# State scan: its input in three bfloat16 parts on 96 rows, spread in one pass; units prepared in another order

## Chip, cores and metric

One core of one Trainium2 chip. The metric is the device time of one execution in microseconds (us). Engines by the names of the profile: PE is TensorE (PEld its weight loads), DVE is VectorE, ACT is ScalarE, POOL is GpSimd, SP is SyncE, which here only issues DMAs.

## What is computed

A block of three layers on x (4, 1024, 128): an attention layer, a mixture-of-experts layer, a state-space (Mamba) layer, and the experts again. The change touches the state-space layer only, all in float32:

```python
xz = x @ W_in;  x_e, z = split(xz)
xc = silu(causal_conv4(x_e) + conv_b)
delta_r, B, C = split(xc @ W_x)
delta = softplus(delta_r @ W_dt + b_dt)
deltaA = exp(delta[..., None] * A)                 # A = -exp(A_log), 256 channels x 16 states
deltaB_x = delta[..., None] * B[:, :, None, :] * xc[..., None]
H = scan over time of  h = deltaA * h + deltaB_x
y = einsum('bldn,bln->bld', H, C) + xc * D
out = (y * silu(z)) @ W_out
```

In front of it x is the sum of three buffers that the expert layer left, normalised; behind it x is added again.

## The kernel before

The stages run one after the other, each in a block of its own. `scan` is the fifth; it lies between the two expert layers and has 4 batches of 1024 time steps.

**Items.** 256 channels x 16 states are 4096 independent scans of a batch. They are cut into 32 items of 128 rows (8 channels x 16 states) and 1024 columns, 128 items in all. Item t passes through the engines so:

- SP, `widen`: a DMA reads 8 rows of delta from DRAM into the 128 rows of `wide`, each row 16 times (ring of 4).
- ACT, `make_decay` (L2200): exp(wide * A) into `decay` (ring of 3).
- PE, `spread_u` (L2163): u = delta * xc, 8 rows of it, is brought to 128 rows by a matmul with a 0/1 matrix, into `ps_u` (ring of 2). Its two halves of 512 columns are a float32 matmul each, on different groups of 32 rows of the array; for that the second half is kept turned by 64 rows (`u1`, written by two DMAs from `ulate` in `turn_u`, L2267).
- DVE, `scan_item`: `ps_u` times B (L2207), then the scan (L2212) into `h` (ring of 3).
- POOL, `weigh` (L2223): h times C into `hc` (ring of 7).
- PE, `sum_states` (L2179): after every four items the 16 states are summed into `ps_y`; for the first group of 128 channels the skip term (L2174) goes ahead. DVE `finish` (L2230) multiplies by silu(z), PE `project_out` (L2190) and DVE `add_x` (L2237) end the batch.

**Units.** What the items of a batch need is prepared for two units of 512 time steps (k = 0, 1) while the items of the batch before run: sum, statistics and normalisation (POOL, DVE, ACT), `turn` (transpose), `conv0`, `conv1`, `z0`, `z1`, `silu`, `dr`, `b`, `c`, `dt0`, `dt1` (matmuls of PE, copies by ACT), `soft` (Abs, Exp, Ln on ACT), `delta` (DVE L2114), `u` (POOL L2150). The unit's matmuls share two PSUM banks `ps_m` in the order of `TURNS`: a matmul waits until the copy (or `add_x`) has emptied the bank two turns before.

**Order.** It is written out by hand. Every engine runs through t = 0..127; at item t it first does its part of the items, then the parts that its table (`PE_AT`, `ACT_AT`, `DVE_AT`, `POOL_AT`, `SP_AT`) lists for step s = t mod 32. PE at step t does `spread_u(t + 1)`, then `sum_states` if four items are due, then the listed parts; ACT does `make_decay(t + 2)` first, SP `widen(t + 4)` last. Each queue is in order, so a part that waits holds up all that stands behind it. `spread_u(t + 1)` waits for scan t - 1, `make_decay(t)` for scan t - 3, scan t for `weigh(t - 3)`. The batch before the first has no items: its parts run in a prologue (`phase` -1), in which unit 1 follows unit 0 by 8 steps; SP issues the first `widen` at its end.

Of the kernel before, what the change touches and what calls it, by code (L numbers as in the profile page):

```python
# [1899 lines left out]


def at_step(table, phase, s):

# [4 lines left out]

# [594 lines left out]
```

## Time and profile before

| | |
|---|---|
| time, median of 3 runs | 2120.41 us (2117.32 to 2122.75) |
| profiled execution: time / span | 2112.2 / 2110.4 us |
| mean granted TensorE clock of the span | 0.81 of full speed |
| busy, whole span: PE / DVE / ACT / POOL | 1544.2 / 1259.0 / 810.7 / 816.1 us |
| scan stage: prologue, until the first item's multiplication on DVE | 1140.6 to 1228.9 us |
| scan stage: items | 1228.9 to 1789.1 us |

A row of the order of time gives start, duration, engine (SPq is SP's DMA issue), line, operation, output and inputs, a count if several were merged, and in brackets the idle time of the engine just before it and what ended it. Matmul durations overlap, so a row's start and its follower's start tell more than its length. A float32 matmul of 512 columns stands in the trace as two MATMUL rows. The clock is 1.2 or 2.4 GHz at any moment; a stretch shows a mean of the two as a share of 2.4 GHz.

### The profile page before, as it was taken

To read this page: it belongs to the slowest core of one execution; us is meant where nothing else is said; L and a number is where in the kernel's file an instruction comes from. 1 tells how busy PE (TensorE), PEld (TensorE's weight loads), DVE (VectorE), ACT (ScalarE), POOL (GpSimd) and SP (SyncE) were. 2 spreads that over 40 slices of the span, in tenths; PEclk is the share of its full clock that TensorE was granted. 3 is DMA by queue.
4 is the path that set the end of the run, shared out by engine and by line. 5 is a ranking of instruction groups with operands and counts; after the bars stand their busy time and mean duration, and the time that the engine had idled before them with its cause. 6 is when DMAs were issued, how large, how long until landed. Compare 5 with 4: busy or idle time off the path is not lost. (4 is left out here: it accounts for less than half of the span.)

```text
span 2110.4 us, 32705 instructions
## 1 busy us (share of the span) xinstructions
PE 1544.2 (73%) x9743; PEld 799.8 (38%) x9744; DVE 1259.0 (60%) x2318; ACT 810.7 (38%) x1132; POOL 816.1 (39%) x752
## 2 busy tenths in 40 slices
PE   3369999999996689474893748687688666463992
PEld 1123343433441477343793212132132111242892
DVE  4466777777780465354341058788787998263332
ACT  3304665656565000021452535535445432120551
POOL 3301111111112100175465046556565666374562
PEclk9657998989998687797996858778687676786996
DMA  4621111111102663433332065465565753533335
GB/s 136 205 79 37 44 45 48 41 55 39 53 5 30 120 103 68 125 108 88 84 92 82 30 159 150 121 169 140 129 150 135 169 159 80 147 101 106 94 92 140
DMA packets 228212, 208.80 MB, mean 99 GB/s; under 512 B 65791, under 2 KB 196834, under 8 KB 225762
## 3 DMA queue, kind: packets, MB, share of 16 engines
q1 hardware_dynamic: 208238, 179.67, 33.5%
q0 software_dynamic: 9216, 19.02, 2.7%
q10 hardware_dynamic: 10624, 8.39, 1.4%
q8 instruction: 75, 1.23, 0.3%
q14 instruction: 59, 0.48, 0.1%
HBM read 147.36 MB, written 57.08 MB: 97 GB/s over the span
## 5 line engine op out<-in xcount | busy, mean ns | idle before, releaser
L674 DVE TENSOR_REDUCE attn_nm<-attn_ps_rows 128x1 f32<-128x512 f32 (+3 forms) x608 | 369.1, 656 | 100.2 <-PE attn_ps_rows L613 79.0
L761 ACT ACTIVATE attn_prob<-attn_ps_cols 128x1024 f32<-128x1024 f32 (+1 forms) x320 | 290.8, 939 | 263.3 <-PE attn_ps_cols L645 261.5
L2223 POOL TENSOR_TENSOR ssm_hc<-ssm_h,ssm_cb 128x1024 f32<-128x1024 f32 x128 | 300.9, 2353 | 225.6 <-DVE ssm_h L2212 151.0
L2212 DVE TENSOR_TENSOR_SCAN ssm_h<-ssm_decay,ssm_ps_u 128x1024 f32<-128x1024 f32 x128 | 292.7, 2287 | 19.8 <-ACT ssm_decay L2200 3.3
L2163 PE MATMUL ssm_ps_u<-ssm_ufirst,ssm_spread 32*128 32x512 f32 x256 | 183.4, 844 | 150.6 <-DVE ssm_h L2212 135.6
L608 PE MATMUL attn_ps_rows<-attn_ks,attn_qs 72*128 72x512 bf16 (+3 forms) x768 | 236.3, 358 | 41.8 <-DMA attn_qs<-parts_dram 35.0
L787 POOL TENSOR_SCALAR_AFFINE_SELECT attn_prob<-attn_prob 128x512 f32<-128x512 f32 x128 | 81.2, 635 | 462.5 <-ACT attn_prob L761 462.5
L2200 ACT ACTIVATE ssm_decay<-ssm_wide,ssm_aneg 128x1024 f32<-128x1024 f32 x128 | 145.8, 1144 | 175.8 <-DVE ssm_h L2212 113.6
L645 PE MATMUL attn_ps_cols<-attn_qs,attn_ks 75*128 75x512 bf16 (+3 forms) x768 | 198.2, 338 | 11.7 <-DMA attn_qs<-attn_nrows 6.0
L2207 DVE TENSOR_TENSOR ssm_ps_u<-ssm_ps_u,ssm_bb 128x1024 f32<-128x1024 f32 x128 | 155.4, 1214 | 67.4 <-PE ssm_ps_u L2163 67.4
L2163 PE MATMUL ssm_ps_u<-ssm_usecond,ssm_spread 32*128 32x512 f32 x256 | 183.6, 845 | 0.0
L664 PE MATMUL attn_ps_o<-attn_prob,attn_vw 128*32 128x512 f32 (+3 forms) x1536 | 171.1, 519 | 0.2 <-POOL attn_prob L787 0.2
L2163 PEld LDWEIGHTS ssm_ps_u<-ssm_ufirst,ssm_spread 32*128 32x128 f32 x256 | 45.7, 233 | 268.1 <-DVE ssm_h L2212 208.8
L608 PEld LDWEIGHTS attn_ps_rows<-attn_ks,attn_qs 72*128 72x128 bf16 x768 | 72.6, 102 | 161.2 <-DVE attn_nm L674 91.5
L1055 DVE TENSOR_TENSOR mem_am<-mem_ps_a,const_strict 128x512 f32<-128x512 f32 x128 | 79.4, 683 | 63.6 <-PE mem_ps_a L980 63.6
L1811 POOL DMA_INDIRECT ey_dram<-ffn2e_out,ffn2e_x x80 | 76.5, 957 | 68.2 <-ACT ffn2e_out L1786 55.6
L645 PEld LDWEIGHTS attn_ps_cols<-attn_qs,attn_ks 75*128 75x128 bf16 x768 | 67.4, 101 | 92.8 <-ACT attn_prob L761 40.4
L1811 POOL DMA_INDIRECT ey_dram<-ffn1e_out,ffn1e_x x80 | 76.6, 958 | 60.8 <-ACT ffn1e_out L1786 48.2
L2179 PE MATMUL ssm_ps_y<-ssm_hc,ssm_gather 128*32 128x512 f32 x512 | 87.5, 818 | 6.4 <-POOL ssm_hc L2223 6.4
L613 PE MATMUL attn_ps_rows<-const_mask_rows,const_identb 128*128 128x128 bf16 x512 | 91.3, 231 | 0.0
L1761 PE MATMUL ffn1e_ps_h<-ffn1e_xT,ffn1e_w 128*128 128x256 f32 x320 | 77.7, 387 | 0.9 <-ACT ffn1e_xT L1798 0.9
L1761 PE MATMUL ffn2e_ps_h<-ffn2e_xT,ffn2e_w 128*128 128x256 f32 x320 | 77.1, 385 | 0.9 <-ACT ffn2e_xT L1798 0.9
(308 smaller groups left out, 2461.8 us busy)
## 6 DMA issues: line engine op xcount, KB each, us to landing
ssm_wide<-delta_dram SPq DMA_DIRECT2D x128, 512.0 KB, 5.8
attn_ks<-parts_dram SPq DMA_DIRECT2D x48, 192.0 KB
attn_qs<-parts_dram SPq DMA_DIRECT2D x48, 192.0 KB
parts_dram<-proj_parts SPq DMA_DIRECT2D x8, 768.0 KB, 3.8
ffn1e_x<-ex_dram SPq DMA_DIRECT2D x40, 130.0 KB, 2.3
ffn2e_x<-ex_dram SPq DMA_DIRECT2D x40, 130.0 KB, 2.3
fT_dram<-proj_f ACTq DMA_DIRECT2D x8, 512.0 KB, 3.8
ffn_w<-in_L_ffn_ew_dram SPq DMA_DIRECT2D x4, 1024.0 KB, 8.8
```

The lines of the kernel that those rows point to most:

```text
L608: done = nc.tensor.matmul(out[:, x * w:(x + 1) * w], qs[k][0:KROWS, h, blk * P:(blk + 1) * P], ks[k][0:KROWS, h, half * QW:half * QW + w], ...
L645: done = nc.tensor.matmul(out[:, x, 0:w], ks[k][:, h, j * P:(j + 1) * P], qs[k][:, h, at:at + w], start=True, stop=True, skip_group_check= ...
L664: done = nc.tensor.matmul(ps_o[32 * h:32 * h + 32, at - ch * QW:at - ch * QW + w], vw[k % 2][:, j, h, :], prob[u % RING][:, h, 0:w], start ...
L674: nc.vector.tensor_reduce(to, ps_rows[bank][:, 0:len(heads) * w].rearrange("p (h w) -> p h w", w=w), AX.X, ALU.max, negate=True).then_inc( ...
L761: nc.scalar.activation(prob[u % RING][:, heads[0]:heads[-1] + 1, 0:w], ps_cols[s % 2][:].rearrange("p b (x q) -> p (b x) q", x=len(heads) ...
L1761: done = nc.tensor.matmul(ps_h[n][z][:, h, :], w12[z][:, n * HIDDEN + h * P:n * HIDDEN + (h + 1) * P], xT[z][:], start=True, stop=True)
L1811: nc.gpsimd.indirect_dma_start(dram["ey"], bass.IndirectOffsetOnAxis(ap=x[q][:, j, TOKEN:TOKEN + 1].bitcast(I32), axis=0), out[q % OUTS][: ...
L2163: done = nc.tensor.matmul(ps_u[t % 2][:, at:at + UNIT], spread[rows, j].rearrange("p n c -> p (n c)"), u[rows, ch, :], start=True, stop=True)
L2200: nc.scalar.activation(decay[t % DECAY_RING][:], wide[t % WIDE_RING][:], ACT.Exp, scale=aneg[:, at:at + 1]).then_inc(decay_ready, 1)
L2207: nc.vector.tensor_tensor(ps_u[t % 2][:], ps_u[t % 2][:], bb[b % 2][:], ALU.mult).then_inc(dbx_done, 1)
L2212: nc.vector.tensor_tensor_scan(h[t % H_RING][:], decay[t % DECAY_RING][:], ps_u[t % 2][:], 0.0, ALU.mult, ALU.add).then_inc(scan_done, 1)
L2223: nc.gpsimd.tensor_tensor(hc[t % HC_RING][:], h[t % H_RING][:], cb[b % 2][:], ALU.mult).then_inc(hc_done, 1)
```

## The change

u is split into three bfloat16 parts whose sum is u: `high` (a copy to bfloat16, ACT), `rest` (POOL), `middle` (ACT), `low` (POOL). `stack_u` copies them with 12 DMAs for each unit (3 parts x 4 groups of 32 rows) into `stack`, 96 rows = 3 parts x 32 channels. `spread` is a bfloat16 0/1 matrix of 96 rows, so that a half of an item takes one bfloat16 matmul, whose sum adds the parts up. `turn_u`, `u1` and `ulate` go. The unit's temporaries share `work` (unit 1 of the first batch uses two slots of `hc`), `finish` writes over silu(z) in place, `hc` has 6 slots for 7. The tables are rewritten, and in the prologue unit 1 follows unit 0 by one step. The work space brings new waits: `conv` for `low` of the unit before, `dt` for its own `silu`, `high` for the landing of the stack copies of the unit before.

```diff
-WIDE_RING, DECAY_RING, H_RING, HC_RING = 4, 3, 3, 7
+WIDE_RING, DECAY_RING, H_RING, HC_RING = 4, 3, 3, 6
 SUM_LAG = 2
-EARLIER = 8
-
-
-PE_AT = {3: [("out", 0)], 4: [("out", 1), ("turn", 0)], 5: [("conv0", 0)], 6: [("conv1", 0)], 7: [("z0", 0), ("z1", 0)],
-         9: [("dr", 0), ("b", 0)], 10: [("c", 0), ("dt0", 0), ("dt1", 0)],
-         15: [("turn", 1)], 16: [("conv0", 1)], 17: [("conv1", 1)], 18: [("z0", 1), ("z1", 1)],
-         20: [("dr", 1), ("b", 1)], 21: [("c", 1), ("dt0", 1), ("dt1", 1)]}
-ACT_AT = {3: [("norm", 0)], 4: [("turn", 0)], 5: [("conv0", 0)], 6: [("conv1", 0)], 7: [("z0", 0), ("z1", 0)], 8: [("silu", 0)],
-          9: [("dr", 0), ("b", 0)], 10: [("c", 0), ("dt0", 0), ("dt1", 0)], 11: [("soft", 0)],
-          14: [("norm", 1)], 15: [("turn", 1)], 16: [("conv0", 1)], 17: [("conv1", 1)], 18: [("z0", 1), ("z1", 1)], 19: [("silu", 1)],
-          20: [("dr", 1), ("b", 1)], 21: [("c", 1), ("dt0", 1), ("dt1", 1)], 22: [("soft", 1)]}
-DVE_AT = {1: [("stats", 0)], 2: [("finish", 1)], 4: [("out", 0)], 5: [("out", 1)], 12: [("stats", 1), ("delta", 0)],
-          18: [("finish", 0)], 23: [("delta", 1)]}
-POOL_AT = {0: [("sum", 0)], 2: [("rstd", 0)], 11: [("sum", 1)], 13: [("rstd", 1), ("u", 0)], 24: [("u", 1)]}
-SP_AT = {1: [("keep", 0), ("residual", 0), ("residual", 1)], 8: [("load", 1)], 6: [("store", 0), ("store", 1)],
-         12: [("keep", 1)], 13: [("delta", 0)], 15: [("load", 2)], 24: [("delta", 1)], 25: [("turned", 1)]}
+SROWS_U = PARTS * 32
+COPIES = PARTS * QUADS * 16
+
+
+PE_AT = {3: [("out", 0), ("turn", 0)], 4: [("out", 1), ("conv0", 0), ("conv1", 0)], 5: [("z0", 0), ("z1", 0)],
+         7: [("dr", 0), ("b", 0)], 8: [("c", 0), ("dt0", 0), ("dt1", 0)],
+         12: [("turn", 1)], 13: [("conv0", 1)], 14: [("conv1", 1)], 15: [("z0", 1), ("z1", 1)],
+         17: [("dr", 1), ("b", 1)], 18: [("c", 1), ("dt0", 1), ("dt1", 1)]}
+ACT_AT = {2: [("norm", 0)], 3: [("turn", 0)], 4: [("conv0", 0), ("conv1", 0)], 5: [("z0", 0), ("z1", 0)], 6: [("silu", 0)],
+          7: [("dr", 0), ("b", 0)], 8: [("c", 0), ("dt0", 0), ("dt1", 0)], 9: [("soft", 0)], 11: [("high", 0)], 12: [("middle", 0)],
+          10: [("norm", 1)], 13: [("turn", 1), ("conv0", 1)], 14: [("conv1", 1)], 15: [("z0", 1), ("z1", 1)], 16: [("silu", 1)],
+          17: [("dr", 1), ("b", 1)], 18: [("c", 1), ("dt0", 1), ("dt1", 1)], 19: [("soft", 1)], 21: [("high", 1)], 23: [("middle", 1)]}
+DVE_AT = {1: [("stats", 0)], 2: [("finish", 1)], 4: [("out", 0)], 5: [("out", 1)], 7: [("stats", 1)], 10: [("delta", 0)],
+          18: [("finish", 0)], 20: [("delta", 1)]}
+POOL_AT = {0: [("sum", 0)], 1: [("rstd", 0)], 6: [("sum", 1)], 8: [("rstd", 1)], 10: [("u", 0)], 11: [("rest", 0)], 12: [("low", 0)],
+           20: [("u", 1)], 22: [("rest", 1)], 24: [("low", 1)]}
+SP_AT = {1: [("keep", 0), ("residual", 0), ("residual", 1)], 3: [("load", 1)], 6: [("store", 0), ("store", 1)],
+         8: [("keep", 1), ("load", 2)], 11: [("delta", 0)], 13: [("stack", 0)], 21: [("delta", 1)], 25: [("stack", 1)]}
 
 
 def at_step(table, phase, s):
...
     if phase >= 0:
         return table.get(s, [])
-    return [x for x in table.get(s, []) if x[1] != 1] + [x for x in table.get(s + EARLIER, []) if x[1] == 1]
+    first = [p for p, k in table.get(s, []) if k == 0]
+    second = [p for p, k in table.get(s - 1, []) if k == 0]
+    loads = [x for x in table.get(s + 2, []) if x[0] == "load"]
+    return [(p, 0) for p in first] + loads + [(p, 1) for p in second]
 
 
 def bank_turns():
...
-        pre = m.sb("pre", [P, 2 * CH, UNIT])
+        work = m.sb("work", [P, 2 * CH, UNIT])
+        parts = m.sb("parts", [P, PARTS, CH, UNIT], BF16)
+        stack = [m.sb(f"stack{k}", [SROWS_U, CH, QUADS, T], BF16) for k in range(2)]
...
-        hc = [m.sb(f"hc{s}", [P, T]) for s in range(HC_RING)]
-        taps = hc[0][:].rearrange("p (o t) -> p o t", t=TAPS)
-        yg = m.sb("yg", [P, CH, T])
-        alog, by_state = yg[0:PER_BATCH, 0, 0:P], yg[0:PER_BATCH, 1, 0:P]
+        hc = m.sb("hc", [P, HC_RING, T])
+        taps = hc[:, 0, :].rearrange("p (o t) -> p o t", t=TAPS)
+        alog, by_state = hc[0:PER_BATCH, 1, 0:P], hc[0:PER_BATCH, 2, 0:P]
+        late_work = hc[:, 3:5, :].rearrange("p s (c t) -> p (s c) t", t=UNIT)
...
             if part == "silu":
                 act.wait_ge(bank_kept, kept_by("z1", n))
                 if b >= 2:
-                    act.wait_ge(yg_ready, 2 * (b - 1))
+                    act.wait_ge(bank_done, turn_of("out", 2 * b - 3) + 1)
...
-                act.wait_ge(delta_ready, n)
-                nc.scalar.activation(soft[:], dtx[:], ACT.Abs).then_inc(abs_ready, 1)
...
+            if part == "high":
+                act.wait_ge(u_ready, n + 1)
+                if n:
+                    act.wait_ge(stacked[1 - k], ((n - 1) // 2 + 1) * COPIES)
+                nc.scalar.activation(parts[:, 0], dtx_of(n), ACT.Copy).then_inc(high_ready, 1)
+                return
+            if part == "middle":
+                act.wait_ge(rest_ready, n + 1)
+                nc.scalar.activation(parts[:, 1], soft_of(n), ACT.Copy).then_inc(middle_ready, 1)
...
-                act.wait_ge(gated_ready, n)
-                done = nc.scalar.activation(pre[:, ch, :], bank[:], ACT.Identity, bias=conv_b[:, ch:ch + 1])
+                if n >= 2:
+                    act.wait_ge(low_ready, n)
+                done = nc.scalar.activation(work_of(n)[:, ch, :], bank[:], ACT.Identity, bias=conv_b[:, ch:ch + 1])
...
-            else:
+            elif part == "u":
                 pool.wait_ge(delta_ready, n + 1)
                 pool.wait_ge(gated_ready, n + 1)
-                if k == 0 and b >= 2:
-                    pool.wait_ge(u_spread, (b - 1) * PER_BATCH)
-                if k == 1 and b >= 1:
-                    pool.wait_ge(u_turned[(b - 1) % 2], ((b - 1) // 2 + 1) * 32)
                 pool.sem_inc(passed, 1)
-                to = ulate if k else u0[b % 2]
-                nc.gpsimd.tensor_tensor(to[:], delta[k][:], gated[b % 2][:, 0:CH, cols(n)], ALU.mult).then_inc(u_ready, 1)
+                nc.gpsimd.tensor_tensor(dtx_of(n), delta[k][:], gated[b % 2][:, 0:CH, cols(n)], ALU.mult).then_inc(u_ready, 1)
+            elif part == "rest":
+                pool.wait_ge(high_ready, n + 1)
+                pool.sem_inc(passed, 1)
+                nc.gpsimd.tensor_tensor(soft_of(n), dtx_of(n), parts[:, 0], ALU.subtract).then_inc(rest_ready, 1)
+            else:
+                pool.wait_ge(middle_ready, n + 1)
+                pool.sem_inc(passed, 1)
+                nc.gpsimd.tensor_tensor(parts[:, 2], soft_of(n), parts[:, 1], ALU.subtract).then_inc(low_ready, 1)
...
         def spread_u(t):
 
             b, ch, j, q = of_item(t)
             if t % PER_BATCH == 0:
-                nc.tensor.wait_ge(u_ready, 2 * b + 1)
-                nc.tensor.wait_ge(u_turned[b % 2], (b // 2 + 1) * 32)
+                for k in range(2):
+                    nc.tensor.wait_ge(stacked[k], (b + 1) * COPIES)
             if t >= 2:
                 nc.tensor.wait_ge(scan_done, t - 1)
-            late = (q + 2) % QUADS
-            for at, rows, u in ((0, slice(32 * q, 32 * q + 32), u0[b % 2]), (UNIT, slice(32 * late, 32 * late + 32), u1[b % 2])):
-                done = nc.tensor.matmul(ps_u[t % 2][:, at:at + UNIT], spread[rows, j].rearrange("p n c -> p (n c)"), u[rows, ch, :],
-                                        start=True, stop=True)
+            for at in (0, UNIT):
+                done = nc.tensor.matmul(ps_u[t % 2][:, at:at + UNIT], spread[:, j].rearrange("p n c -> p (n c)"),
+                                        stack[b % 2][:, ch, q, at:at + UNIT], start=True, stop=True)
             done.then_inc(u_spread, 1)
...
         def finish(dve, b, ch):
             v = b * CH + ch
             dve.wait_ge(y_done, (v + 1) * SETS)
-            if b:
-                dve.wait_ge(bank_done, turn_of("out", 2 * b - 1) + 1)
-            nc.vector.tensor_tensor(yg[:, ch, :], ps_y[:], gated[b % 2][:, CH + ch, :], ALU.mult).then_inc(yg_ready, 1)
+            z = gated[b % 2][:, CH + ch, :]
+            nc.vector.tensor_tensor(z, ps_y[:], z, ALU.mult).then_inc(yg_ready, 1)
...
-        def turn_u(sp, n):
+        def stack_u(sp, n):
             b = n // 2
-            sp.wait_ge(u_ready, n + 1)
+            sp.wait_ge(low_ready, n + 1)
             if b >= 2:
                 sp.wait_ge(u_spread, (b - 1) * PER_BATCH)
             sp.sem_inc(passed_sp, 1)
-            for at in (0, 64):
-                sp.dma_start(u1[b % 2][64 - at:128 - at], ulate[at:at + 64]).then_inc(u_turned[b % 2], 16)
+            for s in range(PARTS):
+                for q in range(QUADS):
+                    sp.dma_start(stack[b % 2][32 * s:32 * s + 32, :, q, cols(n)], parts[32 * q:32 * q + 32, s]).then_inc(stacked[n % 2], 16)
```

## Rows read from the trace of the kernel before

**Rows 1.** Busy time by engine (PE, PEld, DVE, ACT, POOL), clock, in batch 1

```profile
1377.20:1524.30 147.10, 112.64 (x376) 37.26 (x376) 120.11 (x88) 71.00 (x76) 87.89 (x46) 0.77 0.59 147
```

**Rows 2.** Order of time on DVE: two scans in a row without a wait

```profile
1246.10 2.29 DVE L2212 TENSOR_TENSOR_SCAN ssm_h<-ssm_decay,ssm_ps_u 128x1024 f32<-128x1024 f32 x1
...
1249.64 2.29 DVE L2212 TENSOR_TENSOR_SCAN ssm_h<-ssm_decay,ssm_ps_u 128x1024 f32<-128x1024 f32 x1
```

**Rows 3.** Waits of DVE, 1228 to 1800: us in total, times, longest

```profile
DVE ssm_ps_u L2207 <- PE ssm_ps_u L2163: 67.4, 27, 9.4
```

**Rows 4.** DVE in order of time: waits behind conv, first units, batches 0-2

```profile
1264.97 1.23 DVE L2207 TENSOR_TENSOR ssm_ps_u<-ssm_ps_u,ssm_bb 128x1024 f32<-128x1024 f32 x1 [5.95 <-PE ssm_ps_u L2163]
...
1412.35 1.23 DVE L2207 TENSOR_TENSOR ssm_ps_u<-ssm_ps_u,ssm_bb 128x1024 f32<-128x1024 f32 x1 [4.78 <-PE ssm_ps_u L2163]
...
1417.04 1.23 DVE L2207 TENSOR_TENSOR ssm_ps_u<-ssm_ps_u,ssm_bb 128x1024 f32<-128x1024 f32 x1 [1.04 <-PE ssm_ps_u L2163]
...
1557.68 1.23 DVE L2207 TENSOR_TENSOR ssm_ps_u<-ssm_ps_u,ssm_bb 128x1024 f32<-128x1024 f32 x1 [3.03 <-PE ssm_ps_u L2163]
```

**Rows 5.** Order of time on PE: first and last matmul of two spreads

```profile
1357.84 0.69 PE L2163 MATMUL ssm_ps_u<-ssm_ufirst,ssm_spread 32*128 32x512 f32 x1
...
1358.38 0.59 PE L2163 MATMUL ssm_ps_u<-ssm_usecond,ssm_spread 32*128 32x512 f32 x1
...
1363.13 1.21 PE L2163 MATMUL ssm_ps_u<-ssm_ufirst,ssm_spread 32*128 32x512 f32 x1 [2.42 <-DVE ssm_h L2212]
...
1364.15 1.06 PE L2163 MATMUL ssm_ps_u<-ssm_usecond,ssm_spread 32*128 32x512 f32 x1
```

**Rows 6.** Order of time on PE: pairs of bfloat16 matmuls in attention

```profile
151.36 1.06 PE L608 MATMUL attn_ps_rows<-attn_ks,attn_qs 72*128 72x512 bf16 x2
...
304.14 0.60 PE L645 MATMUL attn_ps_cols<-attn_qs,attn_ks 75*128 75x512 bf16 x2
```

**Rows 7.** Order of time on PE: an output projection and a conv

```profile
1393.14 3.78 PE L2190 MATMUL ssm_ps_m<-ssm_wout,ssm_yg 128*128 128x128 f32 x16
...
1412.23 3.70 PE L2022 MATMUL ssm_ps_m<-ssm_xnT,ssm_wconv 128*128 128x512 f32 x8
```

**Rows 8.** Groups by line and form (busy us, mean ns): POOL, and ACT's split

```profile
L2223 POOL TENSOR_TENSOR ssm_hc<-ssm_h,ssm_cb 128x1024 f32<-128x1024 f32 x128 | 300.9, 2353 | 225.6 <-DVE ssm_h L2212 151.0 <-issue 60.4 <-PE ssm_ps_y L2179 13.8
...
L352 ACT ACTIVATE proj_parts<-proj_r 128x1024 bf16<-128x1024 f32 x8 | 8.4, 1051 | 7.3 <-DVE proj_r L287 7.3
```

**Rows 9.** DMA issues: turned copies (ns min/median/max), landing; load; store

```profile
L2267 SPq DMA_DIRECT2D ssm_usecond<-ssm_ulate x8: 502/554/591, 1222.1 to 1651.1; - x8
...
DMA to landing us min/median/max: 3.1/3.5/3.9
...
97.10 0.69 SPq L583 DMA_DIRECT2D attn_ks<-parts_dram  x1
...
1348.98 0.37 SPq L2258 DMA_DIRECT2D delta_dram<-ssm_delta  x1
```

**Rows 10.** Order of time, batch 0: wide behind the turned copies, decay, scan

```profile
1358.63 14.75 SPq L2278 DMA_DIRECT2D ssm_wide<-delta_dram  x8
...
1365.16 1.15 ACT L2200 ACTIVATE ssm_decay<-ssm_wide,ssm_aneg 128x1024 f32<-128x1024 f32 x1 [7.92 <-DMA ssm_wide<-delta_dram]
...
1367.88 2.29 DVE L2212 TENSOR_TENSOR_SCAN ssm_h<-ssm_decay,ssm_ps_u 128x1024 f32<-128x1024 f32 x1
```

**Rows 11.** Order of time on DVE: delta of a second unit among the items

```profile
1346.73 2.16 DVE L2114 SCALAR_TENSOR_TENSOR ssm_delta<-ssm_dtx,ssm_soft 128x1024 f32<-128x1024 f32 x1 [1.44 <-ACT ssm_soft L2070]
```

**Rows 12.** Order of time, prologue: second unit's dr, delta; first wide, scan

```profile
1201.24 3.68 PE L2038 MATMUL ssm_ps_m<-ssm_gated,ssm_wx 128*64 128x512 f32 x4 [9.59 <-ACT ssm_gated L2061]
...
1218.26 1.22 DVE L2114 SCALAR_TENSOR_TENSOR ssm_delta<-ssm_dtx,ssm_soft 128x1024 f32<-128x1024 f32 x1 [19.04 <-ACT ssm_soft L2070]
...
1223.38 9.64 SPq L2278 DMA_DIRECT2D ssm_wide<-delta_dram  x5
...
1232.43 2.29 DVE L2212 TENSOR_TENSOR_SCAN ssm_h<-ssm_decay,ssm_ps_u 128x1024 f32<-128x1024 f32 x1 [2.31 <-ACT ssm_decay L2200]
```

More of the change, by code:

```diff
@@ L1959, in scan @@
         bb, cb = ([m.sb(f"{n}{k}", [P, T]) for k in range(2)] for n in ("bb", "cb"))
-        dtx, soft = m.sb("dtx", [P, CH, UNIT]), m.sb("soft", [P, CH, UNIT])
         delta = [m.sb(f"delta{k}", [P, CH, UNIT]) for k in range(2)]
-        u0, u1 = ([m.sb(f"{n}{k}", [P, CH, UNIT]) for k in range(2)] for n in ("ufirst", "usecond"))
-        ulate = m.sb("ulate", [P, CH, UNIT])
         wide = [m.sb(f"wide{s}", [P, T]) for s in range(WIDE_RING)]
@@ L1981, in scan @@
         abs_ready, exp_ready, ln_ready, delta_ready, u_ready = (m.sem(n) for n in ("abs", "exp", "ln", "delta", "u"))
-        delta_stored, u_turned = m.pair("delta_st"), m.pair("u_turned")
+        delta_stored, stacked = m.pair("delta_st"), m.pair("stacked")
+        high_ready, rest_ready, middle_ready, low_ready = (m.sem(n) for n in ("high", "rest", "middle", "low"))
         wide_loaded = [m.sem(f"wide{s}") for s in range(WIDE_RING)]
@@ L1985, in scan, with work_of, dtx_of, soft_of @@
         yg_ready, out_ready = m.sem("yg"), m.sem("out")
+        def work_of(n):
+            return late_work if n == 1 else work
+        def dtx_of(n):
+            return work_of(n)[:, 0:CH, :]
+        def soft_of(n):
+            return work_of(n)[:, CH:, :]
         def of_item(t):
@@ L2093, in prepare_act @@
                 ch = int(part[-1])
-                act.wait_ge(delta_ready, n)
-                done = nc.scalar.activation(dtx[:, ch, :], bank[:], ACT.Identity, bias=dt_b[:, ch:ch + 1])
+                act.wait_ge(gated_ready, n + 1)
+                done = nc.scalar.activation(work_of(n)[:, ch, :], bank[:], ACT.Identity, bias=dt_b[:, ch:ch + 1])
             done.then_inc(bank_kept, 1)
@@ L2321, in parts @@
                         else:
-                            turn_u(sp, n)
+                            stack_u(sp, n)
                 for s in range(PER_BATCH):
@@ L2351, in _ @@
                 nc.tensor.transpose(ps_y[:, 0:PER_BATCH], by_state, c["ident"][0:PER_BATCH, 0:PER_BATCH]).then_inc(a_turned, 1)
-                pe.wait_ge(made, QUADS)
+                pe.wait_ge(made, PARTS)
                 for j in range(SETS):
-                    done = nc.tensor.transpose(ps_y[:, PER_BATCH + 32 * j:PER_BATCH + 32 * j + 32], spread[0:32, j].rearrange("p n c -> p (n c)"),
-                                               c["ident"][0:32, 0:32])
+                    done = nc.tensor.matmul(ps_y[:, PER_BATCH + 32 * j:PER_BATCH + 32 * j + 32], spread[0:32, j].rearrange("p n c -> p (n c)"),
+                                            c["identb"][0:32, 0:32], start=True, stop=True)
                 done.then_inc(a_turned, 1)
@@ L2437, in _ @@
                 pool.wait_ge(filled, 3)
-                for r in range(QUADS):
+                for r in range(PARTS):
                     nc.gpsimd.affine_select(out=spread[:], in_=spread[:], compare_op=ALU.not_equal, fill=1.0, base=-32 * r,
```

21 lines of the change are left out of this document (12 added, 9 removed).

## The prediction, made before the changed kernel ran

> **What bounds it now.** The busy time by stretches comes first. In batch 1 DVE is busy 120.1 of 147.1 us, PE 112.6 and POOL 87.9 [rows 1], so no engine is full, and the order of time on DVE says why. Without a wait, scan follows scan every 3.54 us [rows 2], of which the scan is 2.29; 32 items would be 113.4 us. The rest of a batch is DVE's work for the units and the batch's end, and waits. The table of waits gives the largest kind: DVE waited 67.4 us for a spread, 27 times, once for 9.4 at the first item and so 58.0 us in 26 waits among the items [rows 3]. The longest of them lie behind steps in which PE has a unit's matmuls to do: 5.95, 4.78 and 3.03 behind a first unit's conv0, 1.04 behind conv1 [rows 4] (one such row of three). PE may do the spread of item t + 1 once scan t - 1 is done, and has until scan t ends. What it does behind that spread in step t delays the spread of t + 2 as soon as this work and two spreads exceed two items, 7.08 us; in a row of heavy steps each item takes PE's work plus one spread. Outside these steps a cheaper spread buys nothing.
>
> **The cheaper spread.** A spread now takes 1.13 us at the upper clock level (1357.84 to 1358.97) and 2.08 at the lower (1363.13 to 1365.21) [rows 5]. The new one is two bfloat16 matmuls of 512 columns on 96 rows. The trace has such pairs on 72 and 75 rows: 0.60 at the upper, 1.06 at the lower level [rows 6]. So 0.53 or 1.02 less. The waits that rows 4 do not hold (20, 41.1 us in all, since 6 make up 16.9) lose one spread where steps follow one another and two where they stand alone: 0.53 to 1.06 each, 10.6 to 21.2 in all. I take **-15**.
>
> **The units' matmuls, moved together.** Step 4 now holds out(1), conv0 and conv1; before, they lay in three steps. out(1) also takes the PSUM bank of out(0), as turn(0) has moved between them, and so waits for add_x behind scan 4. From there PE needs 3.78 for out(1), 3.70 for each conv [rows 7] and 0.60 for the next spread, 11.8 us, while DVE has one item, 3.54: a wait of 8.2 in batches 1 and 2. Batch 0 has no out: 1.06 + 7.40 + 0.60 = 9.1 against 7.08, and 1 more as the first conv starts at the lower level (0 to 3.7, the conv's own length again): 3.0. Together 19.4 against 16.9: **+2.5**. Step 5 gets z0 and z1 on top of the skip term and the first sum. Each is four rows of the kind of which a conv has eight, so 12/8 x 3.70 + 0.60 - 3.54 = 2.6 an item, where z alone in step 7 cost nothing: **+7.8** in three batches.
>
> **The stack on SP's queue.** turn_u issued 2 DMAs at 0.554 each [rows 9], for second units only; stack_u issues 12 for every unit. widen stands behind it on the same in-order queue, ACT's decay waits for widen, and DVE for decay. For the second unit low(1) ends in POOL's step 24, where u(1) ended before, so all that grows is the issue. Before, widen of item 29 went out at 1358.63, ACT could start at 1365.16 and was done at 1366.31, and scan 29 began at 1367.88: 1.57 us to spare [rows 10]. Ten more issues are 5.5 us: 3.9 late, **+11.9** in three batches. For the first unit, delta is in step 10 and low comes behind u, two weighings and rest on POOL: five operations of 2.35 [rows 8] (the weighing's, of the same size; 0.3 more or less for a subtraction with a bfloat16 operand would move this by 0.6), behind a delta of 1.22 and 1.2 of waiting for scan 11: 14.2 us after delta began. 12 issues make it 20.8, the wide and its decay (6.5 + 1.15) 28.5. Scan 17 is due at 1.22 + 7 x 3.54 - 2.29 = 23.7, and with some 3 of waits behind that unit's conv0 and conv1, close to 27: 1.5 late, **+4.5**. ACT's copies of z and its silu for unit 1 stand behind that decay; PE has z ready at about 24.3 and they run from 27.4, so dr and b, and with them the next spread, come 3.1 later: **+9.3**. The price of an issue is not known for such a copy: 0.37 for a plain store, 0.69 for the attention's loads [rows 9], between which the turned copy at 0.554, also SBUF to SBUF, is nearest. With 0.37 these three terms are 16 smaller, with 0.69 14 larger.
>
> **Delta.** Before, DVE waited 1.44 for Ln before a second unit's delta [rows 11]; before a first unit's it came late enough through the statistics, which move to step 7. Now both wait, each 0.5 longer since the spread ahead is shorter: 2 x 1.94 - 1.44 = 2.4 a batch, **+7.3**. The operation itself took 2.16 beside a weighing on POOL, and 1.22 in the prologue [rows 11, 12]; delayed until POOL is nearly through, it takes the latter: 6 x 0.94, **-5.6**.
>
> **Costs at nothing.** high and middle (1.05 each on ACT) and rest and low on POOL [rows 8] fit beside the items, as POOL is busy 87.9 of 147.1 and ACT 71.0; if POOL fell a whole item behind, its 4.7 a unit would show, +28. Six slots of hc: sum_states of a group runs in PE's step before the weighing that needs the slot; only a late step 5 could show it. Of the new waits, conv0 of a second unit needs low(0): there by 14.2, while PE ends that conv at about 17; dt needs its own silu, which dr has waited for; high needs the stack copies of a unit long done, but for the prologue. SP issues load(1) in step 3 for 8, keep(1) and load(2) in step 8 for 12 and 15, the same DMAs at steps where nothing else stands; POOL's and DVE's parts of them come earlier likewise. finish in place and three selects for four end no wait.
>
> **The prologue.** Before, the first scan began 14.2 us behind delta(1) (1218.26 to 1232.43), 9.05 of them from the first widen on [rows 12]. Now, from the same point: high(0), rest(0), u(1), low(0): 1.05 + 3 x 2.35 = 8.1; stack(0), eleven issues and the landing of the last, 6.1 + 3.5 [rows 9], for which high(1) must wait as the parts have one buffer: 9.6; high, rest, middle, low of unit 1: 6.8; twelve issues of stack(1): 6.65; then widen to scan: 9.05. That is 40.2, so 26 more. Against it, unit 1's silu no longer stands behind unit 0's soft, for which PE waited 9.6 [rows 12]; but the two softs now follow one another on ACT. Between 0 and 9.6 I take 3 (four copies and one table load fewer in the way). **+23**.
>
> **Sum.** Items: 2.5 + 7.8 - 15 + 11.9 + 4.5 + 9.3 + 7.3 - 5.6 = 22.7; with the prologue 45.7. The profiled execution of 2112.2 us would take 2158; it lies 8 under the median of 2120.4, which the same sum brings to **2166**. An issue of 0.37 gives 2145 (16 and, for 24 issues in the prologue, 4 less), one of 0.69 2183; with the bounds of conv and spread, 2140 to 2190.
>
> **Rivals.** (1) *Faster.* All 26 waits, those of the merged steps too, shrink by two spreads at the lower level, 2.04 each: -53, so that neither the merged steps nor item 17 cost anything: -53 + 11.9 + 7.3 - 5.6 + 23 = -16, **2104**. It decides from 1.4 us a wait on. For it: the lower level is common, 0.77 is a mean of both [rows 1]. Against: behind conv, where the waits are, PE is at the upper level. 0.10. (2) *SP's queue keeps ahead* and widen is never late: 25.7 less, **2140**. It needs DVE to be late there anyway, or an issue of 0.16 (1.57 / 10). 0.17. (3) *The lower clock.* After a wait of 2.42 us the spread ran at the lower level, the one that came right behind other work at the upper [rows 5]. A shorter spread leaves longer gaps. If the first conv, step 5 and one conv of the second unit run there throughout, 1.06 / 0.60 as long [rows 6], that is 2.8 + 4.3 + 2.8 a batch, 30 in all: **2196**. 0.12. The Trainium skill (TensorE: Matmul & The Clock Gate, HAM oscillation) says that bursts of matmuls which are shorter than the waits between them fall back to the lower clock each time, and advises to keep them together. It speaks against the shorter spread and for the merged steps; the rows agree on the fall. (4) *The spread gets no cheaper*, its weights being loaded twice: the 15 stay, **2181**. 0.04.
>
> **How the numbers follow.** My forecast 0.47. A further 0.10 goes to a loop that gains what the prologue loses, within 0.3% of 2120 (2114 to 2127; 0.3% is about what a measurement of this kernel can tell from no change). Slower by more: 0.47 + 0.17 + 0.12 + 0.04 = 0.80; faster 0.10. The range 2128 to 2198 takes in the forecast with its bounds and rivals 2, 3 and 4, and leaves out the two others, 0.20.
>
> **What would show it.** The first scan 20 to 29 us later; in the order of time on DVE a wait of 6 to 9 before item 6 in batches 1 and 2, about 2.6 before item 7, waits for decay before items 17 and 29; twelve issues of about 0.55 in a row on SP; spread pairs of 0.6 and 1.1. A first scan less than 10 us later, or no wait for decay, would make it wrong.

## The result, and the profile after

The changed kernel takes 2149.81 us (median; 2137.07 to 2162.19) beside 2116.57 (2106.29 to 2122.75) for the kernel before: ratio 1.0156, 95% interval 1.0123 to 1.0189, or 33 us more; the forecast was 46 more. The profiled execution takes 2149.04 us, span 2147.3, against 2112.2. Of these 36.8 us, 1.4 lie ahead of the stage (its first load starts at 1141.93 for 1140.57), 17.7 from there to the first scan (109.6 for 91.9), 15.9 between the start of the first scan and the end of the last (572.6 for 556.6), 2 behind.

Waits of DVE among the items of the changed kernel (us in total, times, longest):

```profile
DVE ssm_ps_u L2234 <- PE ssm_ps_u L2190: 88.2, 25, 32.8
DVE ssm_h L2239 <- ACT ssm_decay L2227: 19.2, 8, 3.3
DVE ssm_delta L2139 <- ACT ssm_work L2084: 11.8, 6, 2.0
```

Without the first item (32.80, and 3.18 for its decay) that is 55.4 us for the spread, where [rows 3] had 58.0; 16.0 for decay, where it had 1.0; 11.8 for Ln, where the three rows of the kind in [rows 11] made 4.3. The order of time on DVE in batch 1 shows where they stand, item by item (6, 7, 17, 19, the second unit's delta, 29):

```profile
1432.78 1.23 DVE L2234 TENSOR_TENSOR ssm_ps_u<-ssm_ps_u,ssm_bb 128x1024 f32<-128x1024 f32 x1 [7.87 <-PE ssm_ps_u L2190]
...
1438.70 1.23 DVE L2234 TENSOR_TENSOR ssm_ps_u<-ssm_ps_u,ssm_bb 128x1024 f32<-128x1024 f32 x1 [2.27 <-PE ssm_ps_u L2190]
...
1486.97 2.29 DVE L2239 TENSOR_TENSOR_SCAN ssm_h<-ssm_decay,ssm_ps_u 128x1024 f32<-128x1024 f32 x1 [2.51 <-ACT ssm_decay L2227]
...
1499.58 1.23 DVE L2234 TENSOR_TENSOR ssm_ps_u<-ssm_ps_u,ssm_bb 128x1024 f32<-128x1024 f32 x1 [5.67 <-PE ssm_ps_u L2190]
...
1509.37 1.63 DVE L2139 SCALAR_TENSOR_TENSOR ssm_delta<-ssm_work 128x1024 f32<-128x1024 f32 x1 [1.97 <-ACT ssm_work L2084]
...
1543.57 2.29 DVE L2239 TENSOR_TENSOR_SCAN ssm_h<-ssm_decay,ssm_ps_u 128x1024 f32<-128x1024 f32 x1 [3.09 <-ACT ssm_decay L2227]
```

The order of time on PE shows what stands ahead of item 6: out(1) waits 3.10 us for add_x, then 3.75 of out and 8.34 of the two convs, and only then the spread. That is now 1.04 us at the lower clock level and 0.60 at the upper, where [rows 5] had 2.08 and 1.13:

```profile
1401.26 1.04 PE L2190 MATMUL ssm_ps_u<-ssm_stack,ssm_spread 96*128 96x512 bf16 x2 [2.51 <-DVE ssm_h L2239]
...
1420.42 3.75 PE L2217 MATMUL ssm_ps_m<-ssm_wout,ssm_gated 128*128 128x128 f32 x16 [3.10 <-DVE ssm_out L2263]
1423.97 8.34 PE L2036 MATMUL ssm_ps_m<-ssm_xnT,ssm_wconv 128*128 128x512 f32 x16
1432.14 0.60 PE L2190 MATMUL ssm_ps_u<-ssm_stack,ssm_spread 96*128 96x512 bf16 x2
```

In the order of time on SP the twelve copies of a second unit run for 8.00 us, and the wide of item 29 goes out behind them:

```profile
1374.50 8.00 SPq L2294 DMA_DIRECT2D ssm_stack<-ssm_parts  x12
1382.62 12.94 SPq L2305 DMA_DIRECT2D ssm_wide<-delta_dram  x8
```

The view of the line in the code gives an issue (ns min/median/max) and the landing, where the turned copies of [rows 9] had 554 ns and 3.5 us:

```profile
L2294 SPq DMA_DIRECT2D ssm_stack<-ssm_parts x96: 585/597/737, 1220.7 to 1690.7; - x96
...
DMA to landing us min/median/max: 2.0/2.0/2.1
```

In the prologue the order of time shows high(1) standing 12.63 us until the copies of unit 0 have landed, and wide behind all 24 of them. From delta(1) to the first scan it is 38.4 us; in [rows 12] it was 14.2:

```profile
1213.04 1.23 DVE L2139 SCALAR_TENSOR_TENSOR ssm_delta<-ssm_hc 128x1024 f32<-128x1024 f32 x1 [7.85 <-ACT ssm_hc L2084]
...
1220.72 23.70 SPq L2294 DMA_DIRECT2D ssm_stack<-ssm_parts  x24
1229.97 1.06 ACT L2090 ACTIVATE ssm_parts<-ssm_hc 128x1024 bf16<-128x1024 f32 x1 [12.63 <-DMA ssm_stack<-ssm_parts]
...
1244.52 7.54 SPq L2305 DMA_DIRECT2D ssm_wide<-delta_dram  x5
...
1251.48 2.29 DVE L2239 TENSOR_TENSOR_SCAN ssm_h<-ssm_decay,ssm_ps_u 128x1024 f32<-128x1024 f32 x1 [3.18 <-ACT ssm_decay L2227]
```

### The profile page after: what moved, and what is told of

The parts are those of the page before. It is cut to its first block and busy times, and to the rows that moved or that the text cites. A ratio compares the mean times of both kernels' runs of the same rounds, so it can differ in the third digit from the quotient of the medians.

```text
span 2147.3 us, 32318 instructions
## 1 busy us (share of the span) xinstructions
PE 1489.8 (69%) x9487; PEld 790.2 (37%) x9488; DVE 1255.3 (58%) x2318; ACT 825.8 (38%) x1147; POOL 848.7 (40%) x767
## 5 line engine op out<-in xcount | busy, mean ns | idle before, releaser
L2190 PE MATMUL ssm_ps_u<-ssm_stack,ssm_spread 96*128 96x512 bf16 x256 | 104.3, 505 | 235.2 <-DVE ssm_h L2239 195.7
L2190 PEld LDWEIGHTS ssm_ps_u<-ssm_stack,ssm_spread 96*128 96x128 bf16 x256 | 18.3, 104 | 330.2 <-DVE ssm_h L2239 243.6
L1576 POOL DMA_INDIRECT ex_dram<-ffn2r_xn,ffn2r_pos x64 | 62.5, 977 | 27.4 <-issue 16.7
```

The costliest lines, as they stand in the source:

```text
L2190: done = nc.tensor.matmul(ps_u[t % 2][:, at:at + UNIT], spread[:, j].rearrange("p n c -> p (n c)"), stack[b % 2][:, ch, q, at:at + UNIT], ...
```

## The experiments

In the profiled executions below the stage's first load starts anywhere between 1122.9 and 1150.4 us, though no edit touches what lies ahead of it. So each run is read inside the stage, and the ratio of whole times stands beside it.

| kernel | load to first scan, us | first to last scan, us | ratio to before (95%) |
|---|---|---|---|
| before | 91.9 | 556.6 | 1 |
| changed | 109.6 | 572.6 | 1.0156 (1.0123 to 1.0189) |
| 1 bfloat16 spread alone, in before | 88.0 | 544.7 | 0.9930 (0.9897 to 0.9962) |
| 2 copies later | 112.1 | 537.7 | 0.9984 (0.9956 to 1.0012) |
| 3 first unit apart | 116.6 | 547.1 | 1.0090 (1.0056 to 1.0124) |
| 4 prologue | 99.8 | 572.1 | 1.0087 (1.0058 to 1.0116) |
| 5 edits 2, 3, 4 | 105.8 | 535.9 | 0.9973 (0.9945 to 1.0002) |
| 6 and Ln earlier | 106.6 | 534.6 | 0.9973 (0.9944 to 1.0002) |
| 7 wait alone | 110.7 | 539.5 | 1.0010 (0.9975 to 1.0044) |
| 8 dr, c and dt back | 109.4 | 554.0 | 1.0142 (1.0079 to 1.0205) |
| 9 edit 5, second unit anew | 105.9 | 518.7 | 0.9875 (0.9832 to 0.9918) |
| 10 and its delta later | 105.8 | 510.2 | 0.9808 (0.9767 to 0.9848) |

**1. The cheaper spread alone**, in the kernel before.

```diff
-        spread = m.sb("spread", [P, SETS, STATES, CPI])
+        spread = m.sb("spread", [P, SETS, STATES, CPI], BF16)
...
-            late = (q + 2) % QUADS
-            for at, rows, u in ((0, slice(32 * q, 32 * q + 32), u0[b % 2]), (UNIT, slice(32 * late, 32 * late + 32), u1[b % 2])):
+            rows = slice(32 * q, 32 * q + 32)
+            for at, u in ((0, u0[b % 2]), (UNIT, u1[b % 2])):
...
```

> The kernel before with the cheaper spread alone: u is one bfloat16 number (its lower bits are left out), the spread matrix is bfloat16, the second half is copied without the turn, so that both halves are two bfloat16 matmuls of 512 columns on the same 32 rows. Units, queues and prologue stay. If the prediction's mechanism holds, a spread costs 1.06 or 0.60 us for 2.08 or 1.13, the 58.0 us of waits for it shrink by about 15 (10 to 21), and the time is 0.7% under the kernel before (-10 to -21 us). Rival 'the spread buys nothing' (waits are those of PE's other work): within 3 us of before. Rival 1 of the prediction (each of 26 waits loses two spreads at the lower level): -50.

The items take 12.0 us less, the waits for the spread 51.3 - 6.7 (first item) = 44.6 for 58.0. So a cheaper spread is worth about what was forecast in this order of the work: the rival that it buys nothing falls, and so does the one of -50. But the gain does not stand where the term of -15 had it. The six waits of the kind in [rows 4], which that term left out, lost 6.7 of the 13.4; the 20 others lost 6.8, for 10.6 to 21.2 forecast. The longest of these 20 stand ahead of item 23. Order of time on DVE, batch 1, that item in the kernel before:

```profile
1488.74 1.23 DVE L2207 TENSOR_TENSOR ssm_ps_u<-ssm_ps_u,ssm_bb 128x1024 f32<-128x1024 f32 x1 [5.00 <-PE ssm_ps_u L2163]
```

And in experiment 1:

```profile
1473.92 1.23 DVE L2207 TENSOR_TENSOR ssm_ps_u<-ssm_ps_u,ssm_bb 128x1024 f32<-128x1024 f32 x1 [4.48 <-PE ssm_ps_u L2163]
```

The clock of the items falls as well, to 0.70 (the same view gives 0.75 for before, 0.72 for the changed kernel); the view of busy time by stretches of experiment 1, columns as in [rows 1]:

```profile
1225.00:1769.00 544.00, 343.37 (x1116) 99.08 (x1116) 467.29 (x322) 247.65 (x259) 336.78 (x169) 0.70 0.58 145
```

The Trainium skill (TensorE: Matmul & The Clock Gate, HAM oscillation) warns of this, bursts that fall back to the lower clock in their waits. The trace agrees on the fall. The items are shorter all the same, as a pair at the lower level (1227.10 to 1228.13) still ends ahead of the scan that runs beside it. But the fall takes back a part of the gain: from the start of the second unit's dr to the spread behind b it is 6.73 us in batch 0, where it was 5.42 in the kernel before, and the wait ahead of item 22 grew from 2.67 to 3.46. Order of time on PE in experiment 1:

```profile
1316.83 3.67 PE L2038 MATMUL ssm_ps_m<-ssm_gated,ssm_wx 128*64 128x512 f32 x4 [2.51 <-ACT ssm_gated L2061]
1320.43 3.19 PE L2038 MATMUL ssm_ps_m<-ssm_gated,ssm_wbc 128*128 128x512 f32 x4
```

**2. The copies later**, when low is there or nearly (SP waits for it 13.4 us in six places, for 72.8); nothing else.

```diff
-         8: [("keep", 1), ("load", 2)], 11: [("delta", 0)], 13: [("stack", 0)], 21: [("delta", 1)], 25: [("stack", 1)]}
+         8: [("keep", 1), ("load", 2)], 11: [("delta", 0)], 16: [("stack", 0)], 21: [("delta", 1)], 28: [("stack", 1)]}
```

> The changed kernel with the stack copies of a first unit in SP's step 16 for 13 and of a second unit in step 28 for 25: SP no longer stands waiting for low, and the same 12 issues come when low is there. Theory (SP's queue: a wait for low and then 12 issues ahead of widen): the waits for decay ahead of items 17 and 29 (16.0 us in the six) go, and of the wait ahead of item 19 (4.1 to 5.7) some 1 to 3 each as ACT's copies of z come earlier: -17 to -25 us against the changed kernel, so +8 to +16 against before. Rival (the copies crowd the transfers of wide, wherever they are issued): the waits for decay move to items 20 and 32 with the same size, and the time stays at +33.

The items take 34.9 us less, more than the 17 to 25 expected. Waits of DVE in experiment 2 (us in total, times, longest):

```profile
DVE ssm_ps_u L2234 <- PE ssm_ps_u L2190: 68.0, 19, 32.8
...
DVE ssm_h L2239 <- ACT ssm_decay L2227: 3.9, 2, 3.4
```

The waits for decay are gone but for the first scan's and one of 0.48 in the last batch. The wait ahead of item 19 (4.13, 5.67, 5.45 in the three batches) is gone entirely, with those of 0.52 ahead of item 20 and 1.9 of those ahead of 15. How a late wide of item 17 made that wait, the changed kernel's order of time on ACT shows:

```profile
1485.79 1.15 ACT L2227 ACTIVATE ssm_decay<-ssm_wide,ssm_aneg 128x1024 f32<-128x1024 f32 x1 [5.85 <-DMA ssm_wide<-delta_dram]
1486.84 1.06 ACT L2106 ACTIVATE ssm_work<-ssm_ps_m 128x512 f32<-128x512 f32 x2
...
1490.48 1.91 ACT L2075 ACTIVATE ssm_gated<-ssm_work 128x2048 f32<-128x2048 f32 x1
```

PE had z ready at 1481.36. Its copies stand behind the decay until 1486.84, silu ends at 1492.39, and dr, b and the next spread follow on PE. The same 96 copies move in this run, so the rival, a crowding of wide's transfers by them, falls.

**3. The first unit's matmuls apart**, as before the change; what follows two steps later.

```diff
-PE_AT = {3: [("out", 0), ("turn", 0)], 4: [("out", 1), ("conv0", 0), ("conv1", 0)], 5: [("z0", 0), ("z1", 0)],
-         7: [("dr", 0), ("b", 0)], 8: [("c", 0), ("dt0", 0), ("dt1", 0)],
+PE_AT = {3: [("out", 0)], 4: [("out", 1), ("turn", 0)], 5: [("conv0", 0)], 6: [("conv1", 0)], 7: [("z0", 0), ("z1", 0)],
+         9: [("dr", 0), ("b", 0)], 10: [("c", 0), ("dt0", 0), ("dt1", 0)],
...
```

> The changed kernel with the first unit's matmuls in the steps of before (turn behind out(1) in 4, conv0 in 5, conv1 in 6, z in 7, dr and b in 9, c and dt in 10) and what follows them two steps later; stack stays in step 25 for the second unit. Theory: the merged steps cost what the prediction charged to them, 10 us (2.5 + 7.8), and dr no longer waits for silu at item 9 (2.0 to 2.7 each): the waits ahead of items 6 and 7 fall from 25.3 us in three batches to 12 to 15, items 9 and 10 from 8 to about 3, so -10 to -18 us against the changed kernel. Rival (the waits only move to the other steps, as PE has the same work to do): 0. The waits for decay and the prologue stay.

The items take 25.5 us less, more than the 10 to 18 expected. The first unit's waits (18.5 ahead of items 6, 6.8 of 7, 6.6 of 9, 1.6 of 10) become 8.8 ahead of 7, 11 and 12, and no scan 17 waits for decay (5.9 in the changed kernel), with the copies now in step 15. Waits of 2.1 to 2.7 ahead of item 17 and of 5 ahead of 21 are left to the second unit, whose parts come two steps later now. Order of time on DVE, batch 1:

```profile
1437.48 1.23 DVE L2234 TENSOR_TENSOR ssm_ps_u<-ssm_ps_u,ssm_bb 128x1024 f32<-128x1024 f32 x1 [1.19 <-PE ssm_ps_u L2190]
...
1502.25 1.23 DVE L2234 TENSOR_TENSOR ssm_ps_u<-ssm_ps_u,ssm_bb 128x1024 f32<-128x1024 f32 x1 [5.09 <-PE ssm_ps_u L2190]
```

The prologue, which runs the same tables, gets 7 longer, so the ratio shows less. There ACT does norm(1) ahead of the copy of turn(0) now, and PE waits 5.78 for that copy, where in the changed kernel it waits 0.69. Order of time on PE:

```profile
1171.23 4.41 PE L2036 MATMUL ssm_ps_m<-ssm_xnT,ssm_wconv 128*128 128x512 f32 x5 [5.78 <-ACT ssm_xnT L2099]
```

**4. The prologue.** A semaphore for each part, the first four wide ahead of the second unit's copies.

```diff
+                for s in range(PARTS):
+                    sp.wait_ge(split[s], 1)
+                    stack_part(sp, 0, s)
                 for t in range(WIDE_RING):
                     widen(sp, t)
+                for s in range(PARTS):
+                    sp.wait_ge(split[s], 2)
+                    stack_part(sp, 1, s)
...
```

> The changed kernel with another prologue only: each of the three parts of a unit has its own semaphore, SP issues the four copies of a part as soon as that part is there, the first four wide go ahead of the second unit's copies, and high(1), middle(1), low(1) each wait only for the landing of their own part of unit 0. Theory (the first scan waits for a chain split, 12 issues, landing, split, 12 issues, wide, decay, of which the landing of all 12 and wide need not stand in it): first scan at about 1238 to 1241 for 1251.5, -10 to -13 us against the changed kernel. Rival (24 issues of 0.6 on SP are the bound whatever their order, behind 1220.7): not before 1248, -3.

From delta(1) (1194.46) to the first scan (1222.75) 28.3 us for 38.4, the items unchanged. So the rival, by which the issues were the bound already, falls. They are most of what is left: in the order of time on SP the 24 now run almost without a gap from 1196.25 to 1215.19:

```profile
1196.25 8.40 SPq L2302 DMA_DIRECT2D ssm_stack<-ssm_parts  x12
1204.75 2.48 SPq L2314 DMA_DIRECT2D ssm_wide<-delta_dram  x4
1207.35 7.84 SPq L2302 DMA_DIRECT2D ssm_stack<-ssm_parts  x12
```

The rest is a longer landing. The first spread starts 5.1 us behind the last issue, in the changed kernel 1.5 (1244.42 to 1245.95), and the view of the copies' line has landings of up to 9.0 us, for 2.1. The four wide, 512 KB each, go out just ahead of these copies; that they are the cause, no run shows by itself. Order of time on PE, and the landing:

```profile
1220.30 1.86 PE L2195 MATMUL ssm_ps_u<-ssm_stack,ssm_spread 96*128 96x512 bf16 x4 [32.41 <-DMA ssm_stack<-ssm_parts]
...
DMA to landing us min/median/max: 2.0/2.0/9.0
```

**5. The three together** (stack in steps 18 and 28).

> The three edits together: the first unit's matmuls in the steps of before (conv0, conv1, z in 5, 6, 7), the stack copies where low is already there (steps 18 and 28), and the prologue with one semaphore for each part. From first to last scan the changed kernel took 572.6 us; the stack edit alone took 34.9 off it, the conv edit 25.5, and the first scan of the prologue edit came 28.3 behind the second unit's delta for 38.4. Theory (three causes, each with its own waits; the waits ahead of items 17 to 22 are counted with the queue in both runs, some 5): 517 to 522 for the items and 28 to 30 for the prologue, so 60 to 66 us under the changed kernel, ratio to before about 0.985 to 0.988. Rival (the removed waits hide one another and the next bound, DVE's 3.54 an item with the work of the units, is near): items not below 530, ratio 0.993 or more.

535.9 and 0.9973 are the rival's numbers, not the theory's. The rival's reason does not hold, as DVE does the same items in 518.7 and 510.2 in experiments 9 and 10. The edits don't add up because edit 3 also moved the second unit, by two steps: there the waits ahead of items 17 (2.18 to 2.58) and 21 (3.83) stay, 18.8 us in all, with no copy on SP's queue to blame; experiment 9, which places this unit anew, takes 17.2 off.

**6. Ln ahead of the next decay.**

```diff
-          9: [("dr", 0), ("b", 0)], 10: [("c", 0), ("dt0", 0), ("dt1", 0)], 11: [("soft", 0)], 13: [("high", 0)], 14: [("middle", 0)],
+          9: [("dr", 0), ("b", 0)], 10: [("c", 0), ("dt0", 0), ("dt1", 0), ("soft", 0)], 13: [("high", 0)], 14: [("middle", 0)],
...
```

> The three edits together, and Abs, Exp and Ln of a unit on ACT right behind its dt in steps 10 and 20, ahead of the next decay and not behind it. Theory (delta waits 1.97 for Ln, since a decay of 1.15 stands ahead of Abs): the six waits for Ln shrink from 1.97 to 0.8, -7 us against the three edits alone. Rival (the decay that now comes behind Ln and a table load is late in its turn): 0 or up to +6, shown by waits of scans 11 and 21 for decay.

The waits shrink from 1.97 to 1.08 and no decay is late, yet the items take only 1.2 us less, not 7: delta takes 2.53 for 1.64. Order of time on DVE, batch 1:

```profile
1435.80 2.53 DVE L2141 SCALAR_TENSOR_TENSOR ssm_delta<-ssm_work 128x1024 f32<-128x1024 f32 x1 [1.08 <-ACT ssm_work L2084]
```

On POOL at the same time:

```profile
1434.89 2.36 POOL L2255 TENSOR_TENSOR ssm_hc<-ssm_h,ssm_cb 128x1024 f32<-128x1024 f32 x1 [1.59 <-issue]
```

Delta ends 1.08 behind the weighing (1437.25), however early it starts.

**7. The wait alone**: SP waits for low in steps 13 and 25, the copies come in 16 and 28.

```diff
+                        elif part == "hold":
+                            sp.wait_ge(low_ready, n + 1)
...
```

> The changed kernel with the stack copies of 12 issues in steps 16 and 28, and in steps 13 and 25, where they stood, only SP's wait for low. It parts the wait from the issues. The prediction's step (before had the same wait and 1.57 us to spare at item 29, so all that is late is the issues): no scan waits for decay, the items take within 3 us of the 537.7 of the run that moves both. Rival (SP standing at low is itself too long, as four items of wide are all that is ahead): scans 17 and 29 wait as in the changed kernel, items 555 to 573.

539.5, and no scan waits for decay but those of experiment 2. The wait is free where it was. The cost is the twelve issues between it and the wide that are due by then: in this run three wide go out behind the wait and ahead of the copies. Order of time on SP, batch 1:

```profile
1462.22 1.80 SPq L2305 DMA_DIRECT2D ssm_wide<-delta_dram  x3
1464.14 7.81 SPq L2294 DMA_DIRECT2D ssm_stack<-ssm_parts  x12
```

**8. The second unit's dr, b and c, dt back in steps 20 and 21**, with the copies in steps 16 and 29.

```diff
-         17: [("dr", 1), ("b", 1)], 18: [("c", 1), ("dt0", 1), ("dt1", 1)]}
+         20: [("dr", 1), ("b", 1)], 21: [("c", 1), ("dt0", 1), ("dt1", 1)]}
...
```

> The changed kernel with the stack copies later (steps 16 and 29), and the second unit's dr and b in PE's step 20, c and dt in 21, as before the change, with what follows them three steps later. Step 21 also has the skip term and a sum of states. With c and dt in 18 the second unit's items had no wait of over 1.0. Theory (the change took 8 to 10 us a batch off the second unit by taking c and dt out of the skip term's step, which the prediction did not count): waits ahead of items 22 and 23 of 2 to 3.5 and 4.5, as with the spread alone, so +18 to +24 us in three batches, items 556 to 562. Rival (the second unit's waits went with the cheaper spread or with the earlier conv): within 4 of 537.7.

554.0, 16.3 more than experiment 2, a little under the theory; the rival falls. Ahead of item 23 stand waits of 3.80, 4.28 and 4.29, ahead of item 22 one of 0.90: 13.3 in all. The order of time on PE in batch 1 shows 7.5 us of skip, sum, c and dt between two spreads:

```profile
1480.01 0.60 PE L2190 MATMUL ssm_ps_u<-ssm_stack,ssm_spread 96*128 96x512 bf16 x2
1480.44 1.88 PE L2201 MATMUL ssm_ps_y<-ssm_gated,ssm_wskip 128*128 128x512 f32 x4
1482.26 1.92 PE L2206 MATMUL ssm_ps_y<-ssm_hc,ssm_gather 128*32 128x512 f32 x16
1484.11 1.98 PE L2052 MATMUL ssm_ps_m<-ssm_gated,ssm_wbc 128*128 128x512 f32 x4
1486.02 1.98 PE L2057 MATMUL ssm_ps_m<-ssm_dr,ssm_wdt 64*128 64x512 f32 x4
1487.94 1.04 PE L2190 MATMUL ssm_ps_u<-ssm_stack,ssm_spread 96*128 96x512 bf16 x4
```

**9 and 10. The second unit placed anew**, on top of 5; in 10 its delta and the rest one step later, the copies of each part by themselves.

```diff
-         14: [("turn", 1)], 15: [("conv0", 1)], 16: [("conv1", 1)], 17: [("z0", 1), ("z1", 1)],
-         19: [("dr", 1), ("b", 1)], 20: [("c", 1), ("dt0", 1), ("dt1", 1)]}
+         13: [("turn", 1)], 15: [("conv0", 1)], 16: [("conv1", 1)], 17: [("z0", 1), ("z1", 1)],
+         20: [("dr", 1), ("b", 1)], 22: [("c", 1), ("dt0", 1), ("dt1", 1)]}
...
```

> The three edits together with the second unit placed anew: turn in PE's step 13 and its copy on ACT ahead of middle(0) in step 14; dr and b in 20, two steps behind silu; c and dt in 22, past the skip term of step 21; what follows four steps later than in the changed kernel, the stack copies in 30. Theory (the waits left ahead of items 17, 2.2 to 2.6, and 21 and 22, 4.35, are dr standing at silu and conv0 standing at a turn copy behind middle): they go, about 20 us in three batches, items 514 to 518 for 535.9, ratio to before about 0.988. Rival (c and dt and the late stack copies only move the wait, to items 23 and 32): items 530 to 540.

> The same, with the second unit's delta, u and parts one step later again, so that DVE no longer waits 1.97 for Ln there, and the three parts' copies issued each when it is there (steps 30, 31, 31), so that they still land ahead of the next batch. Theory: three waits of 1.97 go, and delta, now beside a weighing on POOL, takes up to 2.5 for 1.6: -3 to -6 us against the run with it in step 24, items 509 to 514. Rival (the copies land too late for item 32): a wait of 2 to 5 ahead of items 32, 64 and 96, items 515 to 525.

518.7 (514 to 518 were expected) and 510.2: in experiment 9 the waits ahead of 17 and 21 are gone, in 10 the second unit's for Ln as well. Experiment 10 beats both kernels, at 0.9808 of before. Its waits of DVE, with 25.6 of the 40.6 at the first item:

```profile
DVE ssm_ps_u L2239 <- PE ssm_ps_u L2195: 40.6, 19, 25.6
DVE ssm_stats L2132 <- POOL ssm_x L2151: 6.1, 5, 1.8
DVE ssm_delta L2141 <- ACT ssm_work L2084: 5.9, 3, 2.0
```

## Why the prediction was right, and where not

The side and most of the causes held; the sum came out 9 us too large, 45.7 forecast and 36.8 measured in the profiled executions. That it came so near is luck in part, as larger errors cancel in it: SP's queue 25.7 forecast and 34.9 measured, the prologue 23 and 17.7, all else among the items -3.0 and -19.0 (15.9 - 34.9), and ahead of the stage and behind it nothing and some 3. The first scan came 17.7 later within the stage (19.1 from the span's start), a little under the 20 to 29 that the prediction named as a sign.

- **The merged steps** (2.5 and 7.8): the waits ahead of item 6, 3.62, 7.87, 7.04, are 18.5 for the 19.4 forecast, those ahead of item 7 three times 2.27 for 2.6. Right for these two. Left out was dr: in step 7 it stands 4.08 at silu in each batch, and items 9 and 10 wait 8.2, where in the kernel before items 11 and 12, behind the same matmuls, waited 6.8, which the cheaper spread should have made less.
- **The stack on SP's queue** (11.9 + 4.5 + 9.3 = 25.7): experiment 2 gives 34.9. Scans 29 wait 9.6, scans 17 5.9: together 15.5 for 16.4 (the rest of the 16.0 is one wait of 0.48). The issues and not the wait are to blame (experiment 7), at 0.60 for 0.554. The step that failed in size is "dr and b, and with them the next spread, come 3.1 later": in batch 1 z's copies were 5.5 late, and items 19 and 20 waited 16.8 in three batches, all of it gone with the queue. One reason is a slip: the copies stand behind the decay, which by the same sum ends at 28.5, and 27.4 is where it starts. The other is that z was ready 22.4 behind the start of delta (1458.92 to 1481.36), not 24.3.
- **The cheaper spread, -15 on "the waits that rows 4 do not hold"**: the spread alone is worth that in the old order, but not on these waits (experiment 1). What failed in the changed kernel is that they were taken to stay where they were, less a spread. Most of them stood behind the second unit's matmuls, 32.7 us in three batches of the kernel before, 28.7 with the cheaper spread. In experiment 2 3.2 are left, and the waits for the spread are 35.2 for 58.0, 22.8 less, where the sum had 4.7 less (2.5 + 7.8 - 15). dr, b, c and dt had moved to steps 17 and 18, away from the skip term in 21, and the sum holds nothing for this move. Putting them back costs 16.3 (experiment 8). The prediction named the skip term for z in step 5 and not for c and dt leaving it in step 21.
- **Delta**: the waits, 11.8 - 4.3 = 7.5, are the 7.3 forecast. The gain from its length is 12.6 - 9.8 = 2.8, not 5.6: it took 1.63, not 1.22, since half a microsecond of POOL's weighing was still to come (below).
- **The prologue** (23): within the stage the first scan came 17.7 later, the chain behind delta(1) 38.4 for 40.2 and delta(1) 6.6 earlier for 3. In the chain the landing, 2.0, was taken at 3.5.
- **Rivals**: SP's queue did not keep ahead; the spread did get cheaper; a loop that gains what the prologue loses did not come, as the loop lost 15.9. The faster case fell on the spread, whose -53 was -12.0 by itself (experiment 1), and on the merged steps and the queue, which cost more than that. The lower clock cost less than the 30 priced: the two convs of step 4 took 9.35, 8.34 and 7.97 in the three batches, for 7.40 by [rows 7], and step 5 ran at the upper level. It showed where the rival had not placed it, at dr and b (experiment 1).

Not settled: of the waits that experiment 8 brings back, how much goes to c and dt in the skip term's step and how much to dr and b, as it moves both. An estimate from its rows: b held the spread of item 22 back by 2.3, 3.8 and 2.9 us behind the end of scan 20, and without that the waits ahead of items 22 and 23 would be 1.4 to 1.5 a batch. So some 4 of the 13.3 would be the skip term's step by itself, and some 9 dr and b running into it. The remaining 12 of the 28.7 no run takes apart; in experiment 1 dr stands 2.51 at silu in each batch, in experiment 8, where silu comes four steps ahead of it, not at all.
